# Attention and quantised MLP on one core: the opening reordered, with zero matmuls ahead of it

## What was changed

TensorE begins with 11 matmuls of zeros (128x128 by 128x512, bf16) into bank 7, whose content isn't used. VectorE does all of the first q rope (`first_rope`), the sine step adding the bias itself, and the normalisation of chunk 0 (`normalise_first`), which took ScalarE and two more GpSimd steps. The second zeroing of `v_blk` goes behind the first moments; the moments of chunk 2 and the third zeroing go into half 0. ScalarE's and GpSimd's opening orders follow. Chunk 1 is turned in half 0, behind the first scores, into bank 6, and the first half of its values takes the old place. SyncE issues only the loads of chunks 0 to 2 ahead of the first k masks, those of chunks 3 and 4 between the k and the q masks, and those of chunks 5 to 7 after.

```diff
@@ SyncE
-            for c in range(2, NCH - 2):
-                load_x(c)
-                load_c(c)
+            load_x(2)
+            load_c(2)
...
             sp.wait_ge(masks_zeroed, 4)
             place(K, 0)
-            load_x(NCH - 2)
-            load_c(NCH - 2)
+            for c in range(3, NCH - 3):
+                load_x(c)
+                load_c(c)
             place(Q, 0)
-            load_x(NCH - 1)
-            load_c(NCH - 1)
+            for c in range(NCH - 3, NCH):
+                load_x(c)
+                load_c(c)
             sp.dma_start(late_sb[:, :], late).then_inc(late_loaded, 16)
@@ TensorE
+            pe.wait_ge(parts_zeroed, 2)
+            zeros = [parts[:, :, :].rearrange("p g r -> p (g r)") for parts in nmx_parts]
+            for _ in range(WARM):
+                nc.tensor.matmul(bank[7].rearrange("p (x n) -> p x n", x=4), zeros[0],
+                                 zeros[1].unsqueeze(1).broadcast_to((P, 4, P)), start=True, stop=True, skip_group_check=True)
+
             pe.wait_ge(early_loaded, 16)
             project(K, 0, 5)
...
             values(0, 6, 0)
             values(0, 6, 1)
-            turn_x(1, 4, 0)
-            turn_x(1, 4, 1)
+            values(1, 4, 0)
             for i in range(NH):
                 c = ahead(i)
                 score(i)
...
                     nc.tensor.matmul(bank[7][:, 0:P], bv_bc[:, :], w_o, start=True, stop=True).then_inc(bias_psum, 1)
-                if c < NCH:
+                    turn_x(1, 6, 0)
+                    turn_x(1, 6, 1)
+                if 0 < i and c < NCH:
@@ ScalarE
-            normalise(0, range(TPC))
             act.wait_ge(early_loaded, 16)
+            take_x(0, 3)
             bias_turned(K, 0)
-            take_x(0, 3)
-            bias_turned(Q, 0)
-            normalise(1, range(TPC))
...
-            take_x(1, 4)
+            place_v(0, 6)
+            normalise(1, range(TPC))
             bias_turned(K, 1)
-            place_v(0, 6)
+            take_x(1, 6)
@@ GpSimd
             rope(K, 0)
             moments_of(1)
-            rope(Q, 0)
-            moments_of(2)
             for i in range(NH):
                 n, c = roped_in(i)
                 if c < NCH:
                     rope(n, c)
                 pool.wait_ge(split_done, i + 1)
+                if i == 0:
+                    moments_of(2)
@@ VectorE
+            def first_rope(n, b):
+                dve.wait_ge(proj_psum[n], 1)
+                nc.vector.stream_shuffle(turned[n][:, :], bank[b], [r ^ 16 for r in range(32)]).then_inc(raw_turned[n], 1)
+                nc.vector.scalar_tensor_tensor(out=by_cos[n][:, :].rearrange("p (b s) -> p b s", s=SEQ),
+                                               in0=bank[b].rearrange("p (b s) -> p b s", s=SEQ),
+                                               scalar=b_qk[n],
+                                               in1=cos_sb.unsqueeze(1).broadcast_to((P, BPC, SEQ)),
+                                               op0=ALU.add, op1=ALU.mult).then_inc(roped_cos[n], 1)
+                dve.wait_ge(raw_turned[n], 1)
+                nc.vector.scalar_tensor_tensor(out=by_sin[n][:, :].rearrange("p (b s) -> p b s", s=SEQ),
+                                               in0=turned[n][:, :].rearrange("p (b s) -> p b s", s=SEQ),
+                                               scalar=b_turned[n],
+                                               in1=sin_sb.unsqueeze(1).broadcast_to((P, BPC, SEQ)),
+                                               op0=ALU.add, op1=ALU.mult).then_inc(roped_sin[n], 1)
+                dve.wait_ge(roped_cos[n], 1)
+                dve.wait_ge(roped_sin[n], 1)
+                nc.vector.tensor_tensor(rows[n][0][:, :], by_cos[n][:, :], by_sin[n][:, :], ALU.add).then_inc(rows_ready[n], 1)
+
+            def normalise_first():
+                dve.wait_ge(rstd1_ready, 1)
+                for t in range(TPC):
+                    nc.vector.tensor_scalar(xn[0][:, t, :], res[:, t, :], mv1[:, t, 0:1], rstd1[:, t:t + 1],
+                                            ALU.subtract, ALU.mult).then_inc(xn_ready, 1)
...
             zero_v(0)
+            moments(0, 4)
             zero_v(1)
-            moments(0, 4)
+            normalise_first()
             dve.wait_ge(early_loaded, 16)
             rope(K, 0, 5)
             moments(4, 4)
-            rope(Q, 0, 0)
+            first_rope(Q, 0)
             rope(K, 1, 5)
...
-            moments(8, 4)
-            zero_v(2)
             dve.wait_ge(parts_zeroed, 2)
             for i in range(NH):
...
                     nc.vector.tensor_tensor(att_bias[:, :], bank[7][:, 0:P], bo_bc, ALU.add).then_inc(att_bias_ready, 1)
+                    moments(8, 4)
+                    zero_v(2)
```

More of the change, by code:

```diff
@@ L28 @@
 SCALE = float(HD) ** -0.5
+WARM = 11
 EARLY = {"ident": P, "wk": P, "wq": P, "bk": 1, "bks": 1, "bq": 1, "bqs": 1,
@@ L285, in turn_x @@
                 pe.wait_ge(xn_ready, TPC * c + 2 * part + 2)
-                if c > 1:
+                if c:
                     pe.wait_ge(v_placed, 2 * c)
@@ L294, in values @@
                 pe.wait_ge(c_loaded[c], 16)
-                if c:
+                if c > 1:
                     pe.wait_ge(xT_copied, c + 1)
@@ L525, in normalise @@
             def normalise(c, tiles):
-                act.wait_ge(shift1_ready, c + 1)
+                act.wait_ge(shift1_ready, c)
                 wait(act, xT_psum, c - 1)
@@ L656, in moments_of @@
                 nc.gpsimd.tensor_tensor(rstd1[:, tiles], var1[:, tiles], neg_half[:, :], ALU.pow).then_inc(rstd1_ready, 1)
-                nc.gpsimd.tensor_scalar(neg_mean1[:, tiles], mv1[:, tiles, 0], -1.0, None, ALU.mult).then_inc(rstd1_ready, 1)
-                pool.wait_ge(rstd1_ready, 2 * c + 2)
-                nc.gpsimd.tensor_tensor(shift1[:, tiles], neg_mean1[:, tiles], rstd1[:, tiles], ALU.mult).then_inc(shift1_ready, 1)
+                if c:
+                    nc.gpsimd.tensor_scalar(neg_mean1[:, tiles], mv1[:, tiles, 0], -1.0, None, ALU.mult).then_inc(rstd1_ready, 1)
+                    pool.wait_ge(rstd1_ready, 2 * c + 1)
+                    nc.gpsimd.tensor_tensor(shift1[:, tiles], neg_mean1[:, tiles], rstd1[:, tiles],
+                                            ALU.mult).then_inc(shift1_ready, 1)
             def add_bias(c):
@@ L667, in rope @@
             def rope(n, c):
-                pool.wait_ge(turned_biased[n], c + 1)
+                pool.wait_ge(turned_biased[n], c + 1 if n == K else c)
                 wait(pool, rows_ready[n], c)
```

## The computation

```python
q, k, v = proj(layernorm(x), Wq, bq), proj(ctx, Wk, bk), proj(ctx, Wv, bv)
q = q * cos + rotate_half(q) * sin                # rope, k likewise
attn_w = softmax(einsum('bhqd,bhkd->bhqk', q, k) * scale)
x = x + (einsum('bhqk,bhkd->bhqd', attn_w, v) merged) @ Wo.T + bo
# feed-forward: round(t / s) with s = max|t| / 127 over the whole tensor, for input and weight
x = x + qlinear(gelu(qlinear(layernorm(x), w1, b1)), w2, b2)
```

## Baseline

| what | value |
|---|---|
| time, median of 2 runs | 206.87 us (206.25 to 207.49) |
| the profiled execution: time, span | 207.69 us, 205.9 us |
| busy: TensorE, VectorE, ScalarE, GpSimd | 163.1, 158.9, 135.5, 98.3 us |
| TensorE granted clock, 0 to 20 us, 20 to 30 us, 30 to 60 us | 1.00, 0.83, 1.00 |
| TensorE busy in 0 to 5, 5 to 10, 20 to 25 us | 0.00, 2.93, 2.34 us |
| VectorE shuffle, cosine step of the rope, each | 0.73 us |
| ScalarE bias step of the rope | 0.72 us |
| GpSimd sine step, sum step of the rope, each | 1.27, 1.26 us |
| VectorE idle before the second q shuffle (27.47 us) | 3.62 us |

### One profiled run, no edit

One profiled execution on the slowest core, in us unless ns is written; L12 is line 12 of the kernel. 1 busy time (PEld: TensorE's weight loads), 2 busy tenths in 40 slices (PEclk: granted clock), 3 DMA queues, 4 the chain that ended last, 5 costly groups with the idle time before them and its releaser, 6 DMA issues. The chain is left out here.

```text
span 205.9 us, 8198 instructions
## 1 busy us (share of the span) xinstructions
PE 163.1 (79%) x3460; PEld 112.3 (55%) x3460; DVE 158.9 (77%) x384; ACT 135.5 (66%) x204; POOL 98.3 (48%) x154
## 2 busy tenths in 40 slices
PE   0588599999999999999999899998974673556953
PEld 0236365866857767667577586775752211124742
DVE  6259656869889788797796788893965598988995
ACT  8438086486776857758749548547354699919990
POOL 8379634474954856658559347405123493000000
PEclk9999799999999999999999999999985589655698
DMA  6984641011010010110100101100000000000255
GB/s 184 283 298 168 135 164 54 16 43 55 4 54 27 30 56 16 41 41 17 54 29 29 56 18 45 54 3 3 3 3 0 0 0 0 0 3 27 76 153 153
DMA packets 13172, 12.32 MB, mean 60 GB/s; under 512 B 1488, under 2 KB 9680, under 8 KB 13136
## 3 DMA queue, kind: packets, MB, share of 16 engines
q1 hardware_dynamic: 13136, 11.81, 17.9%
HBM read 5.51 MB, written 2.10 MB: 37 GB/s over the span
## 5 line engine op out<-in xcount | busy, mean ns | idle before, releaser
L766 DVE TENSOR_REDUCE nmx<-banks 128x16 f32<-128x1024 f32 x32 | 37.7, 1219 | 12.3 <-PE banks L320 12.2
L367 PEld LDWEIGHTS banks<-v_blk,hidden 128*64 128x64 f32 x1024 | 31.2, 138 | 6.8 <-issue 5.8
L367 PE MATMUL banks<-v_blk,hidden 128*64 128x18 f32 x1024 | 32.8, 212 | 0.8 <-ACT hidden L588 0.8
L588 ACT ACTIVATE hidden<-banks 128x1024 f32<-128x1024 f32 x32 | 31.0, 1021 | 1.4 <-PE banks L353 1.4
L333 PE MATMUL banks<-hidden,rows_k 32*64 32x128 f32 x1024 | 23.5, 289 | 5.1 <-DMA hidden<-rows_q 2.7
L682 POOL TENSOR_SCALAR var<-mv 128x2 f32<-128x2 f32 x16 | 3.6, 223 | 47.3 <-DVE mv L799 47.3
L333 PEld LDWEIGHTS banks<-hidden,rows_k 32*64 32x64 f32 x1024 | 15.8, 135 | 8.9 <-issue 4.9
L320 PE MATMUL banks<-hidden,rows_q 32*64 32x256 f32 x512 | 17.9, 386 | 2.7 <-ACT hidden L588 1.2
L582 ACT ACTIVATE mT<-banks 128x128 bf16<-128x128 f32 x16 | 4.4, 278 | 23.4 <-PE banks L345 23.4
L926 DVE TENSOR_REDUCE hmax<-hidden 128x1 f32<-128x1024 f32 (+2 forms) x13 | 18.3, 1453 | 1.7 <-ACT hidden L612 1.7
L631 ACT ACTIVATE hidden<-hidden,magic_sb,inv_h 128x2048 f32<-128x2048 f32 (+1 forms) x9 | 15.4, 1798 | 4.6 <-DVE inv_h L944 4.6
(11 more groups left out here) (120 smaller groups left out, 348.1 us busy)
## 6 DMA issues: line engine op xcount, KB each, us to landing
res<-in_x SPq DMA_DIRECT2D x8, 256.0 KB, 5.5
hidden<-in_ctxT SPq DMA_DIRECT2D x8, 256.0 KB, 6.0
hidden<-rows_k SPq DMA_DIRECT2D x32, 64.0 KB, 1.9
hidden<-rows_q SPq DMA_DIRECT2D x32, 64.0 KB, 2.3
out<-res SPq DMA_DIRECT2D x6, 256.0 KB, 2.2
late_sb<-in_late SPq DMA_DIRECT2D x1, 578.0 KB, 5.8
out<-res SPq DMA_DIRECT2D x4, 128.0 KB, 1.8
mid_sb<-in_mid SPq DMA_DIRECT2D x1, 384.5 KB, 6.7
```

The source lines that it names most:

```text
L367: mm = nc.tensor.matmul(bank[6][e * SEQ:(e + 1) * SEQ, (t * PAIRS + j) * VC:(t * PAIRS + j + 1) * VC], probs[i % 2][:, j // 2, j % 2, t, e ...
L588: nc.scalar.activation(probs[i % 2][:, g:g + 2, :, :, :, :].rearrange("p g s t e q -> p (g s t e q)"), scores[:, g:g + 2, :].rearrange("p ...
L766: nc.vector.tensor_reduce(nmx[i % 2][:, g:g + 2, :].rearrange("p g x -> p (g x)"), scores[:, g:g + 2, :].rearrange("p g (x k) -> p (g x) k ...
```

## Measured

About level: a run takes 0.48% more time than it did.

The changed kernel took 208.62 us (median of 43 runs) and the kernel before, in 42 runs beside it, 208.09 us. The ratio is 1.0048, with a 95% interval of 1.0026 to 1.0071: half a per cent slower. The ratio is taken over the runs in the chip's faster state alone, so it isn't exactly the quotient of the two medians. The kernel before took 206.87 us in the two runs that the forecast started from and 208.09 us here, so 1.2 us of the distance between forecast and result lie in that starting value. Each kernel has one profiled execution, and starting points differ between executions even where nothing ahead of them differs: the first projection started between 5.75 and 6.73 us in the eight kernels that issue only three chunks' loads at the start.

The account below looks back on a forecast made before the run. The prediction took the opening as bound by latency, one chain from the first context to the first turned scores; 206.9 - 1.5 (q masks) - 0.9 (rest of the half-iteration) = 204.5 us, predicted as 204.4 us, 202.2 to 206.5 us.

Parts of the forecast that it names:

- The forecast gain of 2.4 us: Whole kernel: 1.5 us from earlier q masks and 0.9 us on top, taken from 206.9 us.
- when the q masks land: Opening, before the turned scores: 12.6 + 2.4 + 2.2 + 2.4 + 2 gives 21.6 us, a gain of only 1.5 us.
- 0.9 us more from a faster rest of the half: Rest of the first half-iteration: runs faster, 0.9 us on top, though TensorE's clock gives back little more.
- The two projections: Start of TensorE: if zeros keep the higher clock, about 1 us saved in the first and as much in q.
- the q rows were ready: First q rope: four VectorE steps of some 0.73 us behind an earlier projection give first rows near 14 us.
- the first scores started: Half 0: first scores wait for the k masks and start near 16.7 us, where they began at 18.28 us.
- 12.6 + 2.4 + 2: First scores' terms: k rows near 12.6 us, k mask issues 2.43 us, about 2 us more to land.
- the maxima ended: Half 0, after the first scores: the two row maxima of 2.36 us end near 20.3 us.
- VectorE's moved work: First half-iteration: moved moments and zeroing (2.5 us) fit into VectorE's idle 3.6 us.
- the context's landing unmoved: Start: the first projection starts when the context lands at 7.03 us, a transfer the change doesn't move.
- the strongest way to no gain: First half-iteration: q masks queue behind later loads, VectorE work delays second q rope; 207.5 us, no chance of its own.

## Review

### Why the prediction was wrong

- **The main cause.** The forecast gain of 2.4 us didn't come, because TensorE's turned scores started no earlier. The change shortened the first chain, up to the row maxima, by 2.15 us, and then waited that much longer for the q masks, which landed no earlier. They share the transfer queue with the loads of `x` and of the context, and the change put four loads (1 MB) directly ahead of them and six more and the weights directly behind. The masks were issued 1.4 us earlier, took 3.0 to 4.4 us from issue to landing instead of 1.8 to 3.3 us, and released TensorE at 23.04 us beside 23.09 us. With the loads spread over the later halves instead, the same masks took 1.9 us, TensorE started its turned scores at 20.77 us, and the time fell to 0.9934 of the kernel before (0.9893 to 0.9974). The change as made was at 1.0048 (1.0026 to 1.0071). The half per cent by which it is slower isn't made in the opening but, as far as the profiles show, behind half 2, see below. Of the 4.2 us between the forecast of 204.4 us and the measured 208.62 us, 1.2 us are the kernel before itself, forecast from 206.87 us in two runs and measured at 208.09 us in 42.
- **The step that failed: when the q masks land.** The prediction added issue times and 2 us of landing, and came to 21.6 us, a gain of 1.5 us. The issues went as counted (issued by 19.19 us, counted 19.6 us; the 2.4 us taken for issuing the q masks, where the kernel before took 3.57 us, came out as 2.37 us). The 2 us of landing were mis-sized: the last mask landed 3.9 us after the issuing ended, up to 4.4 us from its own issue, behind 1 MB of loads, and the gain was 0.05 us. With the last six loads held back and four still ahead, the masks took up to 3.7 us and TensorE started at 22.13 us; with none ahead and all ten directly behind, they took 1.9 us and it started at 20.96 us, when the row maxima were the limit. So the loads ahead are what held the masks. What those behind add isn't settled by one execution of each kernel: with the same order of loads but without the zeros the masks took at most 3.2 us and TensorE started at 22.64 us.
- **The step that failed second: 0.9 us more from a faster rest of the half.** From the first turned scores to the scores of half 1 it took 5.06 us before (23.09 to 28.15) and 5.14 us after (23.04 to 28.18). Getting the q projection done earlier lengthened TensorE's wait for the k masks to 3.73 us and for the q masks to 4.04 us, and its granted clock was 0.50 for 20 to 26 us, where it was 0.77 before. That is the lower of its two levels, 1.2 GHz. With all ten loads moved behind the masks the clock was 1.00 there, and the same stretch took 3.95 us. The Trainium skill, TensorE: Matmul & The Clock Gate, in its part on the HAM clock gate, gives idle stretches as what takes the clock back to half rate; by that rule, the trace agrees: the level fell just after the first long wait (1.00 until 16 us, 0.84 in the next, then 0.50) and stayed down through the second, and with the zeros left out the wait for the k masks was 1.53 us and those scores ran at the full clock, 1.12 us instead of 1.42 us. In that kernel the clock fell in the 3.12 us wait for the q masks.
- **What was right.** The two projections took 1.13 and 1.12 us after the zeros (2.05 and 2.07 us before), the q rows were ready at 13.4 us (14 us was predicted), the first scores started at 15.99 us (16.7 us, though the terms counted for it, 12.6 + 2.4 + 2, give 17.0 us), the maxima ended at 19.89 us (20.3 us), and VectorE's moved work delayed nothing: it still idled 3.61 us before the second q shuffle, beside 3.62 us before. Part of this is luck: the first projection started at 6.37 us and not at 7.03 us. The prediction had the context's landing unmoved, but the change takes the loads of chunks 3 to 5 from behind it, and in the eight kernels without them there it landed between 5.75 and 6.73 us. The prediction also named masks that queue among the loads as the strongest way to no gain, but beside a delay by VectorE that didn't come, and gave it too little weight.
- **Why moving the loads behind the masks was no cure.** It freed the masks (turned scores at 20.96 us) and half 1 began 3.2 us earlier than before. Then TensorE stopped in the middle of its scores, 1.75 us of it waiting for no engine and no data, while the transfer engines were full (0.96 and 1.09 of their time), and worked at half clock from 30 to 36 us; in the profiled execution half 2 began 1.3 us late, and the ratio was 1.005. The stop came with and without the zeros and was absent with the loads spread. It came after 12 of the 32 scores with the zeros and after 23 without these 11 matmuls, so it sits at a fixed place of TensorE's program. The Trainium skill, Runtime: NRT & Kernel Launch, section on instruction fetch mechanics, says that an engine's instructions come in blocks of 16 KiB over a DMA queue of its own; one packet of such a queue began some 0.9 us before the stop. A fetch that is late behind the loads would explain the place, which is argued and not shown: that packet was through 1.3 us before TensorE went on, a second stop (without the zeros) came with the transfer engines at 0.36, and the changed kernel passed the same matmuls with them at 1.01 without a stop.
- **The zeros are not the cause of the half per cent.** Without them the changed kernel was at 1.0042 (0.9994 to 1.0091).
- **Where the half per cent lies.** Half 2 starts equal (36.22 against 36.19 us), so it isn't in the opening. From there to the end the kernel before took 169.7 us and the kernel before with spread loads 169.6 us, while the seven kernels with the new opening took 170.6 to 172.2 us, whatever the order of their loads and with or without the zeros. So about 1 us is lost behind the opening, which is the half per cent in size. In all seven the scores of half 5 start 0.2 to 0.4 us later after those of half 4 than with the old opening (8.53 to 8.72 us beside 8.32 and 8.35 us); in the changed kernel a VectorE cast took 0.96 us there beside 0.58 us, next to a GpSimd operation that ended 0.36 us later. This is one execution of each kernel.
- **What stays open.** Why the new opening makes the later part longer isn't shown, nor where the rest of that 1 us lies. Open too is why the kernel before with spread loads, whose half 2 started 1.4 us early in its profile, was no faster in its times (0.9996, 0.9959 to 1.0033); so an earlier half 2 in one profile isn't yet a shorter time.

### What to carry to other kernels

When a chain of compute ends in a small transfer that releases the next stage, shorten the chain only together with the queue: look at what is issued just ahead of and just behind that transfer, and take its landing time from a stretch with the same traffic. Moving bulk loads by a few microseconds only moves what they collide with; issue each chunk when its consumer is a stage or two away (here 0.9934 with the new opening, and nothing measurable, 0.9996, with the old one). An engine that is made to finish early and then waits may come back at a lower clock, so count the work after the wait at that clock. Compare the stretch behind the part that was changed as well: here an equal start of half 2 hid a loss of about 1 us behind it.

### What the runs showed of the hardware

- Mask transfers of 64 KB took 1.9 us from issue to landing with no loads just ahead of them, even with ten loads directly behind, 2.8 to 3.7 us with 1 MB of loads just ahead, and 3.0 to 4.4 us with 1 MB ahead and more directly behind (2.5 to 3.2 us in another kernel with that order).
- TensorE stopped in the middle of a run of matmuls with all data there, in both kernels with ten loads in one row, for 1.75 us in one and for 1.06 us and then 0.89 us in the other. Leaving 11 matmuls out ahead of it moved the stop by 11 matmuls.
- VectorE's sine step, with two inputs in SBUF, took 1.34 us while GpSimd's sum step ran (10.78 to 12.06 us), and 0.75 us in the kernel without zeros, where it began at 13.67 us, after that GpSimd step had ended (a GpSimd step on 128x4 elements ran beside it and took 1.44 us instead of 1.04 us):

```profile
13.67 0.75 DVE L780 SCALAR_TENSOR_TENSOR by_sinq<-turnedq,early_sb 128x512 f32<-128x512 f32 x1
```

  The Trainium skill, SBUF — State Buffer, section "Who interferes with whom", has a VectorE instruction with two SBUF inputs contending with a GpSimd instruction that reads SBUF; by that rule, the trace agrees.
